# A graph layer on one core: records read back in two transfers, a smaller first piece, bias rows copied to PSUM, the carries loaded on ScalarE's queue

**Profiler page.** How to read it: one execution, slowest core, us unless ns; L and a number is a source line. 1 busy time by engine, 2 the same in 40 slices (tenths; PEclk the granted TensorE clock), 3 DMA queues, 4 the chain that set the end, 5 groups by cost and what they waited for, 6 DMA issues and landing times.

```text
span 1707.4 us, 19212 instructions
## 1 busy us (share of the span) xinstructions
PE 1277.6 (75%) x4677; PEld 786.5 (46%) x4677; DVE 1130.8 (66%) x3533; ACT 507.6 (30%) x986; POOL 1134.4 (66%) x1166
## 2 busy tenths in 40 slices
PE   0007892899999388777777788893899999999428
PEld 0006641455556144444444444562756666666413
DVE  7985548888897689999789999767501102223268
ACT  0004420211122244444344434323332333333210
POOL 2677777777777677777777777740577777775500
PEclk9999965899999579999779999756599999999655
DMA  5001300000000233333333333372012121221632
GB/s 156 8 2 33 105 2 2 2 3 2 2 2 3 69 102 104 104 106 103 104 105 103 103 104 106 105 85 82 9 35 60 47 73 35 61 61 35 178 95 68
DMA packets 97746, 109.33 MB, mean 64 GB/s; under 512 B 41558, under 2 KB 81012, under 8 KB 97652
## 3 DMA queue, kind: packets, MB, share of 16 engines
q0 software_dynamic: 43520, 62.08, 15.9%
q1 hardware_dynamic: 44204, 41.79, 7.7%
q10 hardware_dynamic: 9928, 4.38, 1.0%
HBM read 85.14 MB, written 23.03 MB: 63 GB/s over the span
## 4 chain that ended last, share of the span: by engine, by line
PE 54%; DVE 22%; DMA 8%; issue 5%; ACT 4%; POOL 4%; DVEq 2%; SPq 1%; ACTq 0%; POOLq 0%
PE bank L975 10%; PE bank L964 9%; PE bank L910 9%; DMA RT<-table,POSI 7%; PE bank L882 5%; PE bank L872 5%; PE bank L891 4%; POOL RT L540 2%; ACT RT L654 2%; DVE X L1750 2%; DVE RR L1339 2%; PE bank L850 2%; PE bank L814 2%; DVE RR L1338 1%; PE bank L812 1%
## 5 line engine op out<-in xcount | busy, mean ns | idle before, releaser
L540 POOL DMA_INDIRECT RT<-table,POSI x440 | 425.1, 966 | 140.6 <-PE bank L910 72.9
L530 POOL DMA_INDIRECT recs<-RS,POSI x392 | 399.0, 1018 | 160.4 <-issue 123.2
L910 PE MATMUL bank<-RT 128*128 128x256 f32 x880 | 333.2, 470 | 113.7 <-ACT RT L654 60.3
L654 ACT ACTIVATE RT<-RR,RS 128x128 f32<-128x128 f16 x440 | 230.0, 525 | 330.9 <-PE bank L910 326.5
L554 POOL DMA_INDIRECT RR<-table,SRCSI x256 | 249.1, 973 | 81.7 <-issue 81.7
L910 PEld LDWEIGHTS bank<-RT 128*128 128x128 f32 x880 | 164.8, 220 | 243.5 <-ACT RT L654 149.9
L1338 DVE TENSOR_SCALAR RR<-iota,K,VAL 128x256 f16<-128x256 f16 x516 | 185.4, 359 | 9.6 <-PE bank L872 8.5
L1339 DVE TENSOR_SCALAR RR<-iota,K,KI 128x256 f16<-128x256 f16 x516 | 190.9, 370 | 0.0
L964 PE MATMUL bank<-XN,RQ 128*128 128x512 f32 (+1 forms) x448 | 183.0, 564 | 9.6 <-ACT RT L694 9.2
L975 PE MATMUL bank<-RQ,RT 128*128 128x256 f32 x800 | 176.1, 379 | 0.0
L975 PEld LDWEIGHTS bank<-RQ,RT 128*128 128x128 f32 x800 | 151.8, 190 | 28.2 <-issue 8.6
(11 more groups left out here) (386 smaller groups left out, 1698.6 us busy)
## 6 DMA issues: line engine op xcount, KB each, us to landing
RT<-table,POSI POOLq DMA_INDIRECT x440, 2.7
recs<-RS,POSI POOLq DMA_INDIRECT x392, 2.1
y_dram<-ring_n SPq DMA_DIRECT2D x20, 256.0 KB, 2.2
y_dram<-ring_t SPq DMA_DIRECT2D x20, 256.0 KB, 2.2
RQ<-in_L_ffn_W SPq DMA_DIRECT2D x2, 2048.0 KB, 11.7
RR<-table,SRCSI POOLq DMA_INDIRECT x256, 2.4
RQ<-y_dram SPq DMA_DIRECT2D x8, 512.0 KB, 7.7
RR<-y_dram SPq DMA_DIRECT2D x8, 512.0 KB, 11.7
```

What stands on the lines that cost most here:

```text
L530: gp.indirect_dma_start(recs, at_index(POSI, c), REC[:, c, :], None).then_inc(scattered[h], 16)
L540: gp.indirect_dma_start(ROWS[j % 16], None, table1, at_index(POSI, j)).then_inc(slot[j % 16], 16)
L654: act.activation(SW[j % 8], of_chunk[j // BUNCH % 2][:, :, j % BUNCH], ACT.Copy, scale=REC[:, j:j + 1, 2]).then_inc(sw_ready, 1)
L910: mm(B[j // 2 % 4][:, 0:D], SW[j % 8], ROWS[j % 16], start=(j % 2 == 0), stop=(j % 2 == 1)).then_inc(seg_done, 1)
```

**Starting point.**

- time, median of 3 runs: 1702.32 us (1702.2 to 1702.64)
- the profiled execution: 1709.15 us, span 1707.4 us
- PE, DVE, POOL, ACT busy: 1277.6, 1130.8, 1134.4, 507.6 us
- chain that ended last, by engine: PE 54%, DVE 22%, DMA 8%, issue 5%, ACT 4%, POOL 4%

**Computes.**

```python
xn = layernorm(x)
# 1: gather and segment sum over 50,000 edges (src, dst, edge_weight)
support = xn @ hamilton(weight)
agg = segment_sum(edge_weight[:, None] * support[dst], src, N)
gnn = tanh((agg - mean(agg)) * rsqrt(var(agg) + eps) * gamma + beta)
# 2: a linear attention (8 heads) and an MLP of width 1024
fx = attention(layernorm(xn) * g + b) @ Wo + bo + xn
mix = gelu((layernorm(fx) * g2 + b2) @ W1 + b1) @ W2 + b2_ + fx
x = x + gnn + mix
# 3: graph attention over 32,768 edges gives 4 scores per node;
#    the two best of 4 experts (256 -> 512 -> 256) are summed
e = leaky_relu(a_src[src] + a_dst[dst]); ee = exp(e - segment_max(e))
agg = segment_sum(h[src] * ee / segment_sum(ee)); w = softmax(top2(mean_heads(layernorm(agg))))
x = x + sum(w[e] * (gelu(xn3 @ W1[e] + b1[e]) @ W2[e] + b2[e]) for e in range(4))
```

**Modification.** The records come back in two transfers (56 columns, then 384), each with its own semaphore, index conversion and copy of the node numbers. The first piece of the positions has 56 columns and the second 336. Two bias rows are copied into bank 7 of PSUM, and the additions of them read that copy. `AG` is zeroed by five ScalarE activations instead of a VectorE memset. In the last full group of experts the exponentials of pieces 4 and 5 stand behind experts 0 and 1 instead of 1 and 2. The load of `carried` moves from SyncE's queue to ScalarE's. The semaphore declarations are left out here.

```diff
@@ -19,9 +19,10 @@
 CH = 2 * ((P * C1 + T * (2 * P - 1)) // (2 * P))
+BACK = (slice(0, 56), slice(56, CH))
 TURNS = CH // 16
 BATCH, BATCH2 = 14, 16
-STARTS = ((0, 8 * BATCH), (8 * BATCH, C1))
+STARTS = ((0, 4 * BATCH), (4 * BATCH, C1))
 E2, C2 = 32768, 256
@@ -424,7 +426,8 @@
                 sp.wait_ge(scattered[h], 16 * C1 // 2)
-            sp.dma_start(REC[:, 0:CH, :], recs.rearrange("(p c) f -> p c f", p=P)).then_inc(recs_back, 16)
+            for some, landed in zip(BACK, recs_back):
+                sp.dma_start(REC[:, some, :], recs.rearrange("(p c) f -> p c f", p=P)[:, some, :]).then_inc(landed, 16)
@@ -462,8 +465,7 @@
             load_y(sp, 0)
-            sp.wait_ge(corr_out, 16)
-            sp.dma_start(carried, corr[0:NP, :].rearrange("(t p) f -> p t f", p=P)).then_inc(corr_in, 16)
+            sp.wait_ge(corr_ready, 1)
             load_y(sp, 1)
@@ -537,6 +539,8 @@
                     gp.wait_ge(seg_done, j - 15)
+                if j == BACK[1].start:
+                    gp.wait_ge(chunks_ready, 2)
                 gp.indirect_dma_start(ROWS[j % 16], None, table1, at_index(POSI, j)).then_inc(slot[j % 16], 16)
@@ -645,9 +649,14 @@
             groups_ahead(act, turned2, gelu)
-
-            act.wait_ge(recs_back, 16)
-            act.activation(POSI[:, :], REC[:, 0:CH, 0], ACT.Copy).then_inc(chunks_ready, 1)
+            for n in range(PARTS_N):
+                act.wait_ge(fx_added, PART * n + PART)
+                act.activation(AG[:, PART * n:PART * n + PART, :].rearrange("p t d -> p (t d)").rearrange("p (a b) -> p a b", b=P),
+                               ones[:, :].unsqueeze(1).to_broadcast([P, PART * KT, P]), ACT.Copy, scale=0.0).then_inc(ag_zeroed, 1)
+
+            for part, some in enumerate(BACK):
+                act.wait_ge(recs_back[part], 16)
+                act.activation(POSI[:, some], REC[:, some, 0], ACT.Copy).then_inc(chunks_ready, 1)
@@ -729,10 +738,12 @@
                 piece(g - 1)
-            moe(GROUPS - 1, 4, {1: 4, 2: 5, 3: 6})
+            moe(GROUPS - 1, 4, {0: 4, 1: 5, 3: 6})
             moe(GROUPS, 1)
             act.activation(weight, weight, ACT.Exp, scale=-1.0).then_inc(esc_done, 1)
+            act.wait_ge(corr_out, 16)
+            act.dma_start(carried, corr[0:NP, :].rearrange("(t p) f -> p t f", p=P)).then_inc(corr_in, 16)
             for merge in range(2):
@@ -1227,7 +1238,9 @@
             tt(q4, q4, K0q.unsqueeze(3).to_broadcast([P, T, HEADS, KR]), ALU.mult).then_inc(exp_go, 1)
-            v(tt(XN[:, :, :], XN[:, :, :], rowv[:, 0, :].unsqueeze(1).to_broadcast([P, T, D]), ALU.add))
+            bias_row = B[7][:, 192:192 + D]
+            v(cp(bias_row, rowv[:, 0, :]))
+            v(tt(XN[:, :, :], XN[:, :, :], bias_row.unsqueeze(1).to_broadcast([P, T, D]), ALU.add))
@@ -1360,7 +1373,7 @@
                     ve.wait_ge(fx_added, t + 1)
-                    tt(X[:, t, :], X[:, t, :], rowv[:, 1, :], ALU.add).then_inc(bias_added, 1)
+                    tt(X[:, t, :], X[:, t, :], bias_row, ALU.add).then_inc(bias_added, 1)
                 for j in range(tiles):
@@ -1371,10 +1384,11 @@
             at_once(ranks(0))
+            v(cp(bias_row, rowv[:, 1, :]))
             groups_ahead(ve, center2, mlp_added)
             moved(0)
-            v(ve.memset(AG, 0.0))
+            ve.wait_ge(ag_zeroed, PARTS_N)
@@ -1454,10 +1468,12 @@
             v(cp(B[4][:, :], cut(RR, 6912, 512)))
-            ve.wait_ge(recs_back, 16)
-            v(cp(lo16, REC[:, 0:CH, 1]))
+            ve.wait_ge(recs_back[0], 16)
+            v(cp(lo16[:, BACK[0]], REC[:, BACK[0], 1]))
             pick(0)
             pick(1)
+            ve.wait_ge(recs_back[1], 16)
+            v(cp(lo16[:, BACK[1]], REC[:, BACK[1], 1]))
             for j in range(CH):
```

More of the change, by code:

```diff
@@ L325, in build @@
          vec_step, stats_ready, root_ready, cnt_ready, pre_ready, pos1_ready, wxt_ready, wxt_out, wc_ready,
-         wc_out, hh_ready, xr_ready, tp_done, t_out, proj_done, proj_out, sup_ready, mlp_in, recs_back,
+         wc_out, hh_ready, xr_ready, tp_done, t_out, proj_done, proj_out, sup_ready, mlp_in, ag_zeroed,
          kmax_in, kmax_out, exp_go, exp_done, kv_done, kv_out, qc_ready, qt_done, qt_out, at_done, at_out,
@@ L335, in build @@
                 "vec_step stats_ready root_ready cnt_ready pre_ready pos1_ready wxt_ready wxt_out wc_ready "
-                "wc_out hh_ready xr_ready tp_done t_out proj_done proj_out sup_ready mlp_in recs_back "
+                "wc_out hh_ready xr_ready tp_done t_out proj_done proj_out sup_ready mlp_in ag_zeroed "
                 "kmax_in kmax_out exp_go exp_done kv_done kv_out qc_ready qt_done qt_out at_done at_out "
@@ L346, in build @@
         scattered = [sem(f"scattered{h}") for h in range(2)]
+        recs_back = [sem(f"recs_back{i}") for i in range(2)]
         slot = [sem(f"slot{i}") for i in range(16)]
```

**Outcome.** The edit hardly moved the run time (-0.38%).

The changed kernel takes 1696.37 us (median of six executions, 1692.82 to 1700.88) where the kernel before, run beside it, takes 1702.48: a ratio of 0.9962, 95% interval 0.9946 to 0.9978, so 6.5 us or 0.38% faster. About 19 us had been forecast, and 1675 to 1693 as the range. The execution that was profiled is the slowest of the six, 1700.88 us, span 1699.1 us.

The account below looks back on a forecast made before the run. The prediction put two places on the path: the gap before layer 1's gathers (14 to 17 us, capped at about 15) and the tail (5 us). Less small costs, about 19 us in all gave 1683 us, range 1675 to 1693.

Parts of the forecast that it names:

- one of its signs: The tail's move of the carries' load to ScalarE's queue, claimed as a gain of 5 us, between 1 and 9.
- the tail: Kernel's end, where VectorE waits for the carries: ScalarE issues their load 6 us sooner, gaining 5 us, between 1 and 9.
- sharing the DMA engines with the loads may make the transfer longer: Caveat on the carries' transfer in the tail: with issue 6 us sooner, 5 us of gain was taken.
- The forecast's other place: Gap between MLP and layer 1's gathers, waiting for the scatter of records: 14 to 17 us gained, capped at about 15.
- The bias row in PSUM: Big bias addition over 6400 elements: the scatter's stop beside it, 6.43 us against a median of 0.96, goes; 5.5 us gained.
- The 25 small bias additions in the MLP: Small bias additions reading the row from PSUM may likewise spare the scatter stops: 0 to 4 us gained.
- The smaller first piece: Half the columns halve a 5.99 us scan and take 2.5 us from products and sums: about 5.5 us gained.
- whatever lets it start sooner ... is gained at its end: The scatter is a steady stream on GpSimd, so a sooner start or flow without a stop is gained at its end.
- The two transfers: Read-back of records: first transfer, 56 of 440 columns, lands some 2 us before the whole; conversions shrink by 0.7 us.
- The room: Cap on the gap's gain: VectorE's 10.12 us idle and 5.39 us memset let the scatter end up to about 15 us sooner.
- The two bias copies: Copying the two bias rows into PSUM was forecast to cost under 1 us.
- The exponentials one expert sooner: Last full group of experts: another pair of table loads, feeding a chain that waits for TensorE's end; 0 to 1 us lost.

**Why the prediction was wrong in size and in one of its signs.**

The main cause of the missing gain is the tail. The forecast let the carries be issued sooner on ScalarE's queue and took 5 us of gain from it, between 1 and 9; the runs show a loss of 3 to 4 us. The issue did come sooner: 5.8 us after the carries' scatter, not 12.2. But the transfer of 3200 rows of 96 bytes took 21.4 us in place of 11.4, because the DMA engines served the loads of expert outputs from SyncE's queue beside it; VectorE went on 27.3 us after that scatter instead of 23.7. In other traces it is 27.8 and 27.9 us with the carries on ScalarE's queue, and 25.9 (the old kernel again) and 24.9 with them on SyncE's. With this move alone in the old kernel the time rose from 1703.7 to 1708.1 us (ratio 1.0026, 1.0014 to 1.0038). With the move alone taken back from the changed kernel the ratio was 0.9945 (0.9932 to 0.9958) in place of 0.9962 (0.9946 to 0.9978): the same direction, with intervals that overlap. With the move kept and eight loads held on SyncE until the carries were back, the transfer took 11.7 us and the kernel 1686.2 us (ratio 0.9899). So it is neither the queue nor the small rows, but the loads beside them. The prediction named this ("sharing the DMA engines with the loads may make the transfer longer") and mis-sized it: it let the issue come 6 us sooner and took 5 of gain, which prices the sharing at 1 us, and it cost 10. The Trainium skill's page "DMA: Bandwidth & Descriptors", section "Queues, rings and completion order", says that each DMA engine takes turns between the queues that have work for it; the trace agrees, with 21.4 us beside the loads and 11.7 us with eight of them held back. In its old place, behind four loads in the same queue, the transfer waited for its turn, but the last four loads, which SyncE issued after it, stood behind it: once the carries were back, the old kernel's DMA engines still moved 2 MB, the size of these four loads (355 GB/s from 1630 to 1635 us and 54 to 1640).

The forecast's other place was the gap between the MLP and the gathers of layer 1, where the kernel waits for the scattered records. It was rightly chosen, and its gain rightly signed, but too large: forecast 14 to 17 us, capped at 15. With the carries in their old place, everything else of the change together is worth 0.55% (0.42 to 0.68), some 9 us. Term by term:

- The bias row in PSUM: 5.5 us were forecast, and this held. The scatter beside the big addition takes 0.96 us where it took 6.43. With the pieces of before, the changed kernel issues its last scatter at 558.56, and the old one, in its two other traces, at 564.28 and 565.36: 5.7 to 6.8 us sooner. Between 205 and 235 us the scatters together take 7.0 to 7.2 us more than 0.96 us each in three traces of the old code there, and 0.9 to 1.5 more in four traces with the row in PSUM. The Trainium skill's page "SBUF — State Buffer", section "Who interferes with whom", says that a VectorE instruction with two inputs in SBUF contends with GpSimd instructions that read SBUF and that one with at most one such input, outside its two-port modes, does not. The rows agree: the scatter that took 6.43 us ran beside an addition of two SBUF inputs, and the one of 0.96 beside an addition with one of them in PSUM.
- The 25 small bias additions in the MLP: 0 to 4 us were forecast. From 300 us on the scatters together take 5.9 to 10.7 us more than 0.96 us each in the same three traces, and 3.6 to 5.0 more in the same four. No run has these additions alone changed, so their share is not shown.
- The smaller first piece: 5.5 us were forecast at the scatter's end. The start did come 4.9 us sooner, but the end only 2.2 to 3.1 us (558.56 with 112 columns, against 556.31, 556.34 and 555.49 in three traces with 56). The step that failed is "whatever lets it start sooner ... is gained at its end": VectorE's work on the larger second piece stops the scatters longer, so that 12 of them in place of 14 are issued between 60 and 80 us. Putting the 112 columns back changed the time by nothing that could be measured (0.9965 beside 0.9962).
- The two transfers: about 2.7 us were forecast, from a first transfer that lands sooner and a shorter conversion. From the issue of the read-back to the first gather it was 5.6 us in the old kernel and is 2.6 us where the gap ends with the transfer, so the term is right in itself. In the trace of the changed kernel it is 5.8 us: there ScalarE's zeroing, 5.89 us behind the end of its MLP work, finished later than the first transfer. In two traces of variants it is 3.3 us, and there too the conversion follows the zeroing without a wait. The forecast had let VectorE set the start and had left this out. So the memset of 5.39 us did not vanish; it moved to the engine that converts the indices.
- The room, that is, how much sooner the scatter could end before VectorE sets the gathers' start: 10.12 us of VectorE's idle time and the memset of 5.39 gave 15 us. That was one execution, of 1709.15 us where the timed ones have a median of 1702.32. The same code up to the tail, in two other traces, shows 1.10 and 5.03 us of idle time, with the memset 6.5 and 10.4 us of room, and first gathers at 573.2 and 572.2 in place of 577.05. The sum was taken from an outlying execution, 6.8 us over the median, and much of what it showed was its own: its last scatter was issued at 569.35, the others' at 565.36 and 564.28.

The two bias copies cost 0.42 and 0.43 us, as estimated. A cost that was not forecast is VectorE's first stage: the larger second piece let TensorE's projections begin 1.3 us later (135.4 against 134.1 us). The exponentials one expert sooner were priced at 0 to 1 us lost; from VectorE's first instruction on the batch norm's mean to its first addition for the carries it is 442.1 and 440.4 us in two traces of the old kernel and 441.4 us in the changed one, so no effect is seen beside the 1.7 us by which the old kernel's own traces differ.

Put together: some 9 us gained before the tail and about 3 us lost in it give the 6.5 us measured. The traces put most of the 9 us on the big bias addition, 5.5 to 6.3 us of the scatter's time; how much of the kernel's time each of the bias rows, the two transfers and the zeroing on ScalarE is worth stays open, since none of them was timed alone.

**What to carry to other kernels.**

Moving a small, urgent transfer to another queue brings its issue forward, but not its data when large transfers fill the same DMA engines: hold those back until it has landed, if nothing needs them sooner (here 10 us better than the same kernel without the hold). Before a gap in a trace is summed up, compare the traced execution's own time with the median of the timed ones; a difference of the size of the hoped-for gain may lie in that very gap. When work is moved off an engine that waits, look at what the engine that takes it does next.

**What the runs showed of the hardware that was not expected.**

TensorE's granted clock differs over the same stretch in executions of the same code, and with it the MLP's end, by 5 us. The view by stretches of TensorE, in the first fence of the kernel before, in the second of the same kernel traced again (busy time and count, granted clock as a share of 2.4 GHz, DMA share, GB/s):

```profile
140.00:150.00 10.00, 7.80 (x40) 1.00 0.11 29
310.00:320.00 10.00, 10.00 (x27) 0.89 0.03 2
```

```profile
140.00:150.00 10.00, 7.29 (x25) 0.67 0.03 3
310.00:320.00 10.00, 9.06 (x18) 0.62 0.03 3
```

The projections start at 134.1 us in both, after 78 us without a matmul. Between 140 and 150 us the second trace has part of the stretch at the lower level of 1.2 GHz, the first none. Between 310 and 320 us, where the MLP starts after a stretch of few matmuls, both have a part at that level, the second the larger one. The MLP's first product with its weights begins at 307.47 and 311.66 us, so 4.2 us of the difference are there before the MLP. VectorE's last addition of the MLP begins at 555.81 us in the first and at 560.76 in the second. The changed kernel was traced with 561.79, and its variants with 558.48 to 559.33. Of the 6 us by which its MLP ended later than in the first trace, 1.3 are the change's own later start of the projections; the rest is within what the old kernel's own traces differ by, and whether any of it is the change's is not shown.
